# Mixing a half's aggregation between the tiles of the next fetch

## The chip, the cores and the metric

One core of one Trainium2 chip runs the kernel. The metric is the device time of the whole program in microseconds. TensorE is called PE, VectorE DVE, ScalarE ACT, GpSimd POOL and SyncE SP.

## The reference, cut to what matters

A relational graph layer over 3125 nodes of 64 values and 103125 edges, which come sorted by destination; each edge has one of 16 relations with its own 64 x 64 matrix. Every destination sums its sources' rows, each times its relation's matrix; then follow the residual and a layer norm.

```python
h = feat[src]
def step(m, rw):
    r, w_r = rw
    mask = jnp.where(etypes == r, 1.0, 0.0).astype(h.dtype)
    m = m + mask[:, None] * (h @ w_r)
    return (m, None)
...
out = jax.ops.segment_sum(m, dst, num_segments=feat.shape[0])
...
x = _layernorm(x + _L0_gnn_ref(x, L0_gnn_weight, src, dst, edge_type_16), axis=-1)
```

## The kernel before, in words

The order of the sums is turned round: rows are first summed by (destination, relation), and each sum is multiplied by its relation's matrix once. Edges are cut into tiles of 128, 806 tiles in all; 13 tiles (`GT`) make a half, two halves (`u` = 0 and 1) a turn, and there are 31 turns, the middle ones in a loop whose body holds two. x is kept as three bf16 parts that add up to it (`SPLIT`), in SBUF as `xp` and in DRAM as `x_parts`.

A half goes through these steps.

- **Fetch, own tiles.** The rows of tiles 0 to 3 of a half (`OWN`) are fetched by PE: a one-hot matrix of the sources times `xp`, 25 matmuls of 192 columns for a tile (line 780). 17 of the 25 one-hot blocks come from DVE (`pick`, line 551), eight from ACT (`code`, line 437), both made from the narrowed source indices `src_h` (line 411). The results lie in three PSUM banks, two tiles a bank: half 0 uses banks 0 and 1, half 1 banks 2 and 0. ACT copies each pair of tiles to `rows` (`take_pair`, lines 447 and 448) and counts this in `own_rows`.
- **Fetch, gathered tiles.** Tiles 4 to 12 are gathered by POOL, one indirect DMA a tile (line 368), from `x_parts` to `rows`. Ahead of gathers 0, 2, 4, 6 and 8 POOL asks how far PE has come (`keep_pace`): for the second, third and fourth own tile of the same half (`own_done`), for the end of the other half's aggregation (`agg_ready`), and for the first own tile after that. The landing of the first six is counted in `rows_in`, of the last three in `late_in`.
- **Aggregation.** PE multiplies each tile's rows with a one-hot of (destination, relation) keys, three matmuls of 112 columns a tile, 39 a half (line 815), into two banks `agg[u]`. DVE makes that one-hot (`onehots`, line 617). The column at which a tile lands is read from registers (`window_starts`). ACT then takes the sums to `aggT` and clears the banks (`take_agg`, lines 423 and 415).
- **Relate.** Once a turn PE multiplies `aggT` with the weights (`relate`, line 828), ACT copies the result (`take_rel`), PE transposes it (`turn_rel`, line 835) and DVE adds it to the output (`add_rel`, line 634).

Each engine runs its own order, written out by hand in a function `turn`. PE's, from turn 1 on, is: the four own tiles of half 1 of this turn; relate of the turn before; the aggregation of half 0; the transpose; the four own tiles of half 0 of the next turn; the aggregation of half 1. ACT's and DVE's `turn` follow it: each half's picks are made while the half before is in work. `fetch_own` first waits for the half's picks and codes and for the copies of an earlier half that free its PSUM bank (`own_rows`, line 775); `aggregate` waits for the cleared banks, the one-hots, the copied own tiles, then ahead of tile 4 for `rows_in` and ahead of tile 10 for `late_in`.

Of the kernel before, what the change touches and what calls it, by code (L numbers as in the profile page):

```python
# [5 lines left out]
def gnn_resnorm(nc, x, src, dst, etype, weight, out):  # L6
# [20 lines left out]
    GT = 13  # L27
    OWN = (4, 4)
    LATE = GT - 3
# [51 lines left out]
    with ctx:  # L81
# [95 lines left out]
        gidx_ready, rows_in, late_in = sem2("gidx_ready"), sem2("rows_in"), sem2("late_in")  # L177
# [140 lines left out]
        def _(pool):  # L318
# [19 lines left out]
            def keep_pace(i, u, k):  # L338

                if is_first(i):  # L340
                    return
                if k in (0, 2, 4):
                    pool.wait_ge(own_done[u], own_turns(i, u) * OWN[u] + (2 + k // 2))
                elif k == 6 and u == 0:
                    pool.wait_ge(agg_ready[1], i)
                elif k == 6:
                    pool.wait_ge(agg_ready[0], i + 1)
                elif k == 8 and u == 0:
                    pool.wait_ge(own_done[1], own_turns(i, 1) * OWN[1] + 1)
                elif k == 8 and not is_last(i):  # L350
                    pool.wait_ge(own_done[0], own_turns(i + 1, 0) * OWN[0] + 1)
                else:
                    return
                pool.nop(nofuse=True)

            def fetch(i, u, odd):
                if not is_first(i):
                    pool.wait_ge(agg_ready[u], i)
                pool.wait_ge(gidx_ready[u], i + 1)
                pool.nop(nofuse=True)  # L360
                if not has_own(i, u):
                    for j in range(OWN[u]):
                        pool.indirect_dma_start(
                            rows[:, u, j, :], None, x_parts,
                            bass.IndirectOffsetOnAxis(ap=gidx[:, u, j:j + 1], axis=0)).then_inc(first_in, 16)
# [21 lines left out]
        def _(act):  # L387
# [98 lines left out]
            def turn(i, odd, more=True):  # L486
                if more and not is_first(i):
                    narrow_sources(i + 1, 0, not odd)
                if not is_first(i):
                    take_agg(i - 1, 1)  # L490
                if more and not is_first(i):
                    act_picks(i + 1, 0, 0, not odd)
                if has_own(i, 1):
                    take_pair(i, 1, 0, odd)
                if more and not is_first(i):
                    act_picks(i + 1, 0, 1, not odd)
                if has_own(i, 1):
                    take_pair(i, 1, 1, odd)
                if more:
                    act_picks(i + 1, 0, 2, not odd)  # L500
                if not is_first(i):
                    take_rel(i - 1)
                if more:
                    act_picks(i + 1, 0, 3, not odd)
                    group_indices(i + 1, 0)
                if more:
                    narrow_sources(i + 1, 1, not odd)
                take_agg(i, 0)
                if more:
                    act_picks(i + 1, 1, 0, not odd)  # L510
                    take_pair(i + 1, 0, 0, not odd)
                    act_picks(i + 1, 1, 1, not odd)
                    act_picks(i + 1, 1, 2, not odd)
                    take_pair(i + 1, 0, 1, not odd)
                    act_picks(i + 1, 1, 3, not odd)
                    group_indices(i + 1, 1)
            group_loop(act, turn, last=LAST)
            turn(LAST, False, more=False)
            take_agg(LAST, 1)
# [23 lines left out]
        def _(dve):  # L543
# [120 lines left out]
            def turn(i, odd, more=True):  # L664
                if is_first(i):
                    pass
                elif more:
                    picks(i + 1, 0, not odd)
                else:
                    dve.wait_ge(again_done[0], 1)  # L670
                    dve.wait_ge(again_done[1], 1)
                    take_mean(x_sb, x_mean, x_centered, NB)
                if not is_first(i):
                    onehots(i, 1)
                if not is_first(i):
                    add_rel(i - 1)
                if more:
                    picks(i + 1, 1, not odd)
                    onehots(i + 1, 0)
                else:  # L680
                    add_x()
                    add_rel(i)
# [74 lines left out]
        def _(pe):  # L757
# [10 lines left out]
            def fetch_own(i, u, odd):  # L768
# [9 lines left out]
                def product(h, b):  # L778
                    hot = pick[u][:, b, h * P:(h + 1) * P] if b < VPICK else code[u][:, b - VPICK, h * P:(h + 1) * P].bitcast(f8)
                    return nc.tensor.matmul(own_slot(u, h), hot,  # L780
                                            xp[:, b, 0:SPLIT, :].rearrange("p s d -> p (s d)"), start=(b == 0), stop=(b == NB - 1))
                for h in range(own_count(u, odd)):
                    if u == 1 and h == 2:
                        pe.wait_ge(own_rows[0], (i + 1) * 4)
                    for b in range(NB):
                        if is_first(i) and h == 0 and b < VPICK:
                            pe.wait_ge(pick_ready[u], b + 1)
                        elif is_first(i) and h == 0 and b == VPICK:
                            pe.wait_ge(act_pick_ready[u], 1)
                        last = product(h, b)  # L790
                    last.then_inc(own_done[u], 1)
# [6 lines left out]
            def aggregate(i, u, odd, at):  # L798

# [9 lines left out]
                for j in range(GT):  # L809
                    if j == OWN[u]:  # L810
                        pe.wait_ge(rows_in[u], (i + 1) * (16 * (LATE - OWN[u])))
                    if j == LATE:
                        pe.wait_ge(late_in[u], (i + 1) * (16 * (GT - LATE)))
                    for s in range(SPLIT):
                        last = nc.tensor.matmul(  # L815
# [3 lines left out]
                last.then_inc(agg_ready[u], 1)  # L819
# [18 lines left out]
            fetch_own(0, 0, False)  # L838
# [17 lines left out]
            def turn(i, odd, more=True):  # L856
                if has_own(i, 1):
                    fetch_own(i, 1, odd)
                if is_first(i):
                    pe.wait_ge(par_in, 16)  # L860
                    aggregate(i, 0, odd, window_starts(i, 0))
                    fetch_own(i + 1, 0, not odd)
                    aggregate(i, 1, odd, window_starts(i, 1))
                    pe.wait_ge(w_centered, 2)
                    return
                relate(i - 1)
                aggregate(i, 0, odd, window_starts(i, 0))
                turn_rel(i - 1)
                if more:
                    fetch_own(i + 1, 0, not odd)  # L870
                else:
                    transpose_x(0, 3)
                aggregate(i, 1, odd, window_starts(i, 1))
# [68 lines left out]
```

## Time and profile before

| | |
|---|---|
| runs | 1004.92, 1004.99, 1007.56 us (median 1004.99) |
| profiled execution | 1001.96 us, its span 999.7 us |
| mean granted TensorE clock | 0.906 of 2.4 GHz |
| PE busy | 808.9 us (81% of the span) |
| DVE, ACT, POOL busy | 605.7, 577.7, 540.4 us |
| gathers by POOL | 562 |

Durations are from the one profiled execution. A busy PE is not PE at its peak, since matmuls are pipelined and their ends are modelled. PE runs at one of two levels of clock, 1.2 and 2.4 GHz; the granted clock of a stretch is the mean of the two as a share of the higher. "issue" as a releaser means that the engine waited for nothing that the profile shows, "remote" that the release could not be matched to an instruction.

### The profile page before, as it was taken

What the parts mean: (1) busy time and instruction counts of PE and PEld (TensorE: products, weight loads), DVE (VectorE), ACT (ScalarE), POOL (GpSimd) and SP (SyncE); (2) the same over time, 40 slices, a digit from 0 to 9 for tenths busy, and PEclk for the clock granted to TensorE, in tenths of its full rate; (3) what the DMA queues carried; (4) which work ended last, traced back from release to release, by engine and by line L of the source; (5) the groups of instructions that cost most, each with busy time, mean ns of one, the idle gap of its engine ahead of it and who ended that gap; (6) DMA issues with size and microseconds to landing.
All of it is one profiled execution on the core that took longest, in us unless ns stands there. A gap on an engine that the chain in (4) does not pass through costs nothing.

```text
span 999.7 us, 26040 instructions
## 1 busy us (share of the span) xinstructions
PE 808.9 (81%) x9121; PEld 758.7 (76%) x9122; DVE 605.7 (61%) x2018; ACT 577.7 (58%) x1095; POOL 540.4 (54%) x576
## 2 busy tenths in 40 slices
PE   3397798888888878888889888888887798878885
PEld 3287787877877777877778778788786787877874
DVE  6675565674655756656657557566575564755634
ACT  6356565655565665656655655656555565655632
POOL 4745555555555555555555555555555554555550
PEclk9699988989998999899989898898999988989897
DMA  7212121121221221112212212212212121221111
GB/s 198 60 52 62 51 60 55 56 59 50 58 61 48 62 60 48 58 52 61 57 51 58 61 55 56 61 47 58 61 47 61 47 61 55 53 58 47 37 40 42
DMA packets 29422, 57.96 MB, mean 58 GB/s; under 512 B 11416, under 2 KB 11666, under 8 KB 29402
## 3 DMA queue, kind: packets, MB, share of 16 engines
q0 software_dynamic: 17984, 36.87, 13.7%
q1 hardware_dynamic: 11264, 20.41, 7.2%
q10 hardware_dynamic: 154, 0.42, 0.1%
q8 instruction: 13, 0.21, 0.1%
q14 instruction: 7, 0.06, 0.0%
HBM read 55.25 MB, written 2.40 MB: 58 GB/s over the span
## 4 chain that ended last, share of the span: by engine, by line
PE 67%; issue 14%; another core or an unknown queue 8%; ACT 7%; DVE 2%; DMA 1%; ACTq 0%; POOL 0%; DVEq 0%; POOLq 0%
PE own L780 51%; PE agg L815 11%; ACT code L437 5%; PE rel L828 4%; ACT rows L448 1%; DMA x_sb<-in_x 1%; PE rel L835 0%; PE own L925 0%; DVE outT L659 0%; ACT rows L447 0%; DMA rows<-x_parts,gidx 0%; DVE onehot L617 0%; DVE x_sb L693 0%; DVE xp L570 0%
## 5 line engine op out<-in xcount | busy, mean ns | idle before, releaser
L368 POOL DMA_INDIRECT rows<-x_parts,gidx x558 | 530.8, 951 | 433.5 <-PE own L780 149.3
L780 PE MATMUL own<-xp,pick 125*128 125x192 bf16 x4148 | 438.0, 263 | 64.1 <-issue 47.2
L551 DVE TENSOR_SCALAR pick<-src_h,node 125x516 bf16<-125x516 f16 x1037 | 408.9, 473 | 117.2 <-ACT src_h L411 113.0
L780 PEld LDWEIGHTS own<-xp,pick 125*128 125x128 bf16 x4148 | 380.9, 105 | 90.6 <-issue 80.6
L437 ACT ACTIVATE code<-src_h,node_off 125x516 uint8<-125x516 f16 x488 | 323.0, 721 | 12.4 <-remote 10.8
L447 ACT ACTIVATE rows<-own 128x384 bf16<-128x384 f32 x122 | 59.9, 491 | 294.3 <-remote 161.1
L815 PE MATMUL agg<-onehot,rows 128*128 128x112 bf16 x2418 | 157.3, 222 | 86.7 <-issue 68.5
L780 PE MATMUL own<-xp,code 125*128 125x192 bf16 x1952 | 218.6, 257 | 5.8 <-issue 4.8
L815 PEld LDWEIGHTS agg<-onehot,rows 128*128 128x128 bf16 x2418 | 136.2, 103 | 103.2 <-issue 101.2
L780 PEld LDWEIGHTS own<-xp,code 125*128 125x128 fp8e4 x1952 | 177.2, 103 | 9.7 <-issue 6.5
L634 DVE TENSOR_TENSOR outT<-outT,rel 64x32 f32 x124 | 22.3, 180 | 252.1 <-PE rel L835 177.4
L617 DVE TENSOR_SCALAR onehot<-ramp,krel 128x112 bf16<-128x112 bf16 x806 | 148.9, 262 | 4.8 <-ACT krel L482 4.8
L423 ACT ACTIVATE aggT<-agg 64x512 f32<-64x512 f32 x124 | 73.0, 589 | 63.7 <-remote 48.5
L828 PE MATMUL rel<-w_pair,aggT 128*128 128x64 f32 x496 | 62.8, 277 | 6.3 <-issue 6.3
L415 ACT ACTIVATE agg<-zeros 128x1024 f32<-128x1024 bf16 x64 | 65.8, 1028 | 2.0
L828 PEld LDWEIGHTS rel<-w_pair,aggT 128*128 128x128 f32 x496 | 60.3, 196 | 6.4 <-issue 6.4
L411 ACT ACTIVATE src_h<-src_b 125x516 f16<-125x516 int32 x61 | 38.2, 627 | 0.0
L448 ACT ACTIVATE rows<-own 128x128 bf16<-128x128 f32 x122 | 33.1, 271 | 0.0
L455 ACT ACTIVATE rel_rows<-rel 128x64 f32<-128x64 f32 x31 | 6.9, 222 | 23.9 <-remote 21.0
L835 PE MATMUL rel<-ident,rel_rows 128*64 128x128 f32 x31 | 9.4, 302 | 4.8 <-ACT rel_rows L455 4.0
L403 ACT ACTIVATE gidx<-idx 128x13 int32 (+1 forms) x62 | 13.0, 210 | 0.0
L760 PE MATMUL own<-ident,src_f 62*128 62x62 f32 x13 | 1.6, 313 | 12.9 <-DVE src_f L572 12.9
(67 smaller groups left out, 85.0 us busy)
## 6 DMA issues: line engine op xcount, KB each, us to landing
src_b<-in_src SPq DMA_DIRECT2D x61, 258.0 KB
rows<-x_parts,gidx POOLq DMA_INDIRECT x562
x_parts<-xp SPq DMA_DIRECT2D x1, 728.0 KB
x_parts<-xp SPq DMA_DIRECT2D x1, 672.0 KB
out<-x_sb SPq DMA_DIRECT2D x2, 224.0 KB
x_sb<-in_x ACTq DMA_DIRECT2D x1, 364.0 KB
x_sb<-in_x SPq DMA_DIRECT2D x1, 336.0 KB
src_i<-in_src SPq DMA_DIRECT2D x1, 312.0 KB
```

Of the source, the lines that this page charges most:

```text
L368: pool.indirect_dma_start(rows[:, u, j, :], None, x_parts, bass.IndirectOffsetOnAxis(ap=gidx[:, u, j:j + 1], axis=0)).then_inc(rows_in[u] ...
L411: act.activation(src_h[u][:, :, 0:w], src_b[u][0:NP, 0:CUT * w].rearrange("p (c w) -> p c w", c=CUT), ACT.Copy, bias=-float(MID)).then_inc ...
L415: act.activation(agg[u][:, :, :], zeros[:, :].rearrange("p (h k) -> p h k", h=2), ACT.Copy).then_inc(agg_copied[u], 1)
L423: act.activation(aggT[q * D:(q + 1) * D, :, u, :], agg[u][q * D:(q + 1) * D, :, :].rearrange("d h (n r two) -> d r (h n) two", r=RQ, two=2 ...
L437: last = act.activation(code[u][:, b, 0:CUT * w].rearrange("p (c w) -> p c w", c=CUT), src_h[u][:, :, 0:w], ACT.Abs_reciprocal_sqrt, bias= ...
L447: act.activation(rows[:, u, 2 * k:2 * k + n, 0:SPLIT * D], pair[:, 0:n, 0:SPLIT * D], ACT.Copy, scale=1.0 / PICK).then_inc(own_rows[u], 1)
L448: act.activation(rows[:, u, 2 * k:2 * k + n, SPLIT * D:RP * D], pair[:, 0:n, 0:D], ACT.Copy, scale=1.0 / PICK).then_inc(own_rows[u], 1)
L551: v.tensor_scalar(pick[u][:, b, 0:CUT * cut_width(u, odd)], src_h[u][:, :, 0:cut_width(u, odd)], node[:, b:b + 1], PICK, ALU.is_equal, ALU ...
L617: last = v.tensor_scalar(onehot[:, u, j, :], ramp[:, :, 0:R], krel[:, bass.ds(i * (2 * GT) + (u * GT + j), 1)], None, ALU.is_equal)
L780: return nc.tensor.matmul(own_slot(u, h), hot, xp[:, b, 0:SPLIT, :].rearrange("p s d -> p (s d)"), start=(b == 0), stop=(b == NB - 1))
L815: last = nc.tensor.matmul(agg[u][:, int(j >= HALF[1]), bass.ds(at[j], KEYS)], rows[:, u, j, s * D:(s + 2) * D], onehot[:, u, j, :], start= ...
L828: last = nc.tensor.matmul(rel[:, 0:D], aggT[:, q, :, :].rearrange("d u n -> d (u n)"), w_pair[:, q, :], start=(q == 0), stop=(q == RQ - 1))
```

## The change: what it does

PE's fetch and aggregation, so far one after the other, are cut into pieces and mixed. A new function `slot(i, u)` stands for each half: the aggregation of tiles 0 to 3 of half u, then own tile 0 of the same half of the next turn; the aggregation of tiles 4 to 6, own tile 1; (in half 0 relate of the turn before); tiles 7 to 9, own tile 2; tiles 10 to 12, own tile 3; (in half 0 the transpose). Half 1's fetch thus moves from the turn that uses it to the turn before.

Landings are counted for three gathers at a time in `rows_in`, a new `mid_in` and `late_in`. POOL's questions are put to the own tiles of the other half's slot: gathers 0, 2 and 4 wait for its tiles 0, 1 and 2, gather 6 for its aggregation, gather 8 for tile 0 of the half's own slot. ACT and DVE get new orders to match: ACT copies the second pair of a half and takes its sums a slot later than before, and makes each half's eight codes in two blocks; DVE's `add_rel` comes a turn later. In turn 0 two of the first four gathers of half 1 wait for the second own tile.

```diff
-    LATE = GT - 3
+    MIDDLE, LATE = GT - 6, GT - 3
...
-                if k in (0, 2, 4):
-                    pool.wait_ge(own_done[u], own_turns(i, u) * OWN[u] + (2 + k // 2))
+                if k % 2 == 1:
+                    return
+                if k < 6 and u == 1 and not is_last(i):
+                    pool.wait_ge(own_done[0], own_turns(i + 1, 0) * OWN[0] + (1 + k // 2))
+                elif k == 6 and u == 1:
+                    pool.wait_ge(agg_ready[0], i + 1)
+                elif k == 8 and u == 1 and not is_last(i):
+                    pool.wait_ge(own_done[1], own_turns(i + 1, 1) * OWN[1] + 1)
+                elif k < 6 and u == 0:
+                    pool.wait_ge(own_done[1], own_turns(i, 1) * OWN[1] + (1 + k // 2))
                 elif k == 6 and u == 0:
                     pool.wait_ge(agg_ready[1], i)
-                elif k == 6:
-                    pool.wait_ge(agg_ready[0], i + 1)
-                elif k == 8 and u == 0:
-                    pool.wait_ge(own_done[1], own_turns(i, 1) * OWN[1] + 1)
-                elif k == 8 and not is_last(i):
+                elif k == 8 and u == 0 and not is_last(i):
                     pool.wait_ge(own_done[0], own_turns(i + 1, 0) * OWN[0] + 1)
...
-                        bass.IndirectOffsetOnAxis(ap=gidx[:, u, j:j + 1], axis=0)).then_inc(rows_in[u] if j < LATE else late_in[u], 16)
+                        bass.IndirectOffsetOnAxis(ap=gidx[:, u, j:j + 1], axis=0)).then_inc((rows_in[u], mid_in[u], late_in[u])[(j - OWN[u]) // 3], 16)
```

ACT's new order, in its `turn`:

```diff
+                if not is_first(i):
+                    if more:
+                        narrow_sources(i + 1, 0, not odd)
+                    take_pair(i, 0, 1, odd)
+                    take_agg(i - 1, 0)
+                    if more:
+                        act_picks(i + 1, 0, 0, not odd)
+                        act_picks(i + 1, 0, 1, not odd)
                     take_pair(i, 1, 0, odd)
                 if more:
                     act_picks(i + 1, 0, 2, not odd)
+                    act_picks(i + 1, 0, 3, not odd)
+                if not is_first(i):
+                    group_indices(i, 1)
+                if more:
+                    narrow_sources(i + 1, 1, not odd)
+                if not is_first(i):
+                    take_pair(i, 1, 1, odd)
+                    take_agg(i - 1, 1)
+                if more:
+                    act_picks(i + 1, 1, 0, not odd)
+                    act_picks(i + 1, 1, 1, not odd)
+                    take_pair(i + 1, 0, 0, not odd)
+                    act_picks(i + 1, 1, 2, not odd)
+                    act_picks(i + 1, 1, 3, not odd)
                 if not is_first(i):
                     take_rel(i - 1)
                 if more:
                     group_indices(i + 1, 0)
```

PE's new order:

```diff
+            def slot(i, u, more):
+                at = window_starts(i, u)
+                may_aggregate(i, u)
+                aggregate(i, u, at, 0, OWN[u])
+                if more:
+                    may_fetch(i + 1, u)
+                    own_tile(i + 1, u, 0)
+                aggregate(i, u, at, OWN[u], MIDDLE)
+                if more:
+                    own_tile(i + 1, u, 1)
+                if u == 0 and not is_first(i):
+                    relate(i - 1)
+                aggregate(i, u, at, MIDDLE, LATE)
+                if more:
+                    own_tile(i + 1, u, 2)
+                aggregate(i, u, at, LATE, GT)
+                if more:
+                    own_tile(i + 1, u, 3)
+                if u == 0 and not is_first(i):
+                    turn_rel(i - 1)
```

`may_fetch`, `own_tile` and `may_aggregate` are the old `fetch_own` and the head of the old `aggregate`, with the same waits; `aggregate` waits for a landing ahead of tiles 4, 7 and 10.

## Rows read from the trace of the kernel before

**Rows 1.** The page: chain that ended last, share of the span by engine.
```profile
PE 67%; issue 14%; another core or an unknown queue 8%; ACT 7%; DVE 2%; DMA 1%; ACTq 0%; POOL 0%; DVEq 0%; POOLq 0%
```

**Rows 2.** The chain over one turn, 584 to 616: start us, us, what.
```profile
584.15 10.01 PE own L780 x100
594.16 1.76 PE rel L828 x16
595.92 1.87 PE agg L815 x38
...
600.29 10.06 PE own L780 x100
```

**Rows 3.** PE in order of time, same turn: start, us, line, count, [idle before, releaser].
```profile
598.12 0.21 PE L815 MATMUL agg<-onehot,rows 128*128 128x112 bf16 x1 [0.33 <-issue]
598.88 0.29 PE L835 MATMUL rel<-ident,rel_rows 128*64 128x128 f32 x1 [0.55 <-issue]
600.29 2.13 PE L780 MATMUL own<-xp,pick 125*128 125x192 bf16 x17 [1.12 <-issue]
...
606.07 1.57 PE L780 MATMUL own<-xp,pick 125*128 125x192 bf16 x17
...
608.13 1.57 PE L780 MATMUL own<-xp,pick 125*128 125x192 bf16 x17
...
610.20 0.76 PE L815 MATMUL agg<-onehot,rows 128*128 128x112 bf16 x12
611.32 0.21 PE L815 MATMUL agg<-onehot,rows 128*128 128x112 bf16 x1 [0.36 <-issue]
612.04 0.21 PE L815 MATMUL agg<-onehot,rows 128*128 128x112 bf16 x1 [0.51 <-issue]
612.77 1.39 PE L815 MATMUL agg<-onehot,rows 128*128 128x112 bf16 x25 [0.53 <-issue]
614.92 0.32 PE L780 MATMUL own<-xp,pick 125*128 125x192 bf16 x1 [0.75 <-issue]
```

**Rows 4.** Stretches of that turn: busy us of each engine (count), granted clock, DMA.
```profile
584.15:592.34 8.19, 8.19 (x80) 8.00 (x81) 7.66 (x23) 5.70 (x10) 4.88 (x6) 0.80 0.28 72
600.30:608.50 8.20, 8.20 (x80) 7.93 (x80) 7.29 (x21) 5.79 (x10) 4.05 (x5) 0.79 0.13 39
584.15:614.92 30.77, 26.62 (x296) 25.14 (x297) 18.73 (x64) 18.20 (x36) 16.91 (x19) 0.89 0.20 56
```

**Rows 5.** GpSimd in order of time: first and last gather of three runs of four.
```profile
582.74 0.95 POOL L368 DMA_INDIRECT rows<-x_parts,gidx  x1 [1.93 <-remote]
...
586.50 0.95 POOL L368 DMA_INDIRECT rows<-x_parts,gidx  x1 [0.31 <-issue]
...
594.52 0.95 POOL L368 DMA_INDIRECT rows<-x_parts,gidx  x1 [1.54 <-PE own L780]
...
598.28 0.95 POOL L368 DMA_INDIRECT rows<-x_parts,gidx  x1 [0.30 <-issue]
...
606.98 0.95 POOL L368 DMA_INDIRECT rows<-x_parts,gidx  x1 [1.58 <-PE own L780]
...
610.74 0.95 POOL L368 DMA_INDIRECT rows<-x_parts,gidx  x1 [0.30 <-issue]
```

**Rows 6.** ACT in order of time: copies of own tiles, same turn.
```profile
582.02 0.49 ACT L447 ACTIVATE rows<-own 128x384 bf16<-128x384 f32 x1 [3.52 <-remote]
582.41 0.27 ACT L448 ACTIVATE rows<-own 128x128 bf16<-128x128 f32 x1
...
594.20 0.49 ACT L447 ACTIVATE rows<-own 128x384 bf16<-128x384 f32 x1 [2.24 <-PE own L780]
...
612.94 0.49 ACT L447 ACTIVATE rows<-own 128x384 bf16<-128x384 f32 x1 [3.56 <-remote]
```

**Rows 7.** PE's waits, whole kernel: us in total, times, longest us.
```profile
PE own L780 <- ACT code L437: 15.2, 16, 1.3
...
PE agg L815 <- DMA rows<-x_parts,gidx: 1.3, 1, 1.3
```

More of the change, by code:

```diff
@@ L503, in turn @@
                 if more:
-                    act_picks(i + 1, 0, 3, not odd)
                     group_indices(i + 1, 0)
[L506 to L516, printed above, removed]
             group_loop(act, turn, last=LAST)
             turn(LAST, False, more=False)
+            take_agg(LAST, 0)
             take_agg(LAST, 1)
@@ L680, in turn @@
                 else:
+                    add_rel(i - 1)
                     add_x()
@@ L766, in _, with may_fetch @@
             edge_transposes(src_f, own[0:2], srcT_done)
-            def fetch_own(i, u, odd):
+            def may_fetch(i, u):
                 if not is_first(i):
@@ L777, in fetch_own, with own_tile @@
                     pe.wait_ge(own_rows[0], i * 4)
-                def product(h, b):
+            def own_tile(i, u, h):
+                if u == 1 and h == 2:
+                    pe.wait_ge(own_rows[0], (i + 1) * 4)
+                for b in range(NB):
+                    if is_first(i) and h == 0 and b < VPICK:
+                        pe.wait_ge(pick_ready[u], b + 1)
+                    elif is_first(i) and h == 0 and b == VPICK:
+                        pe.wait_ge(act_pick_ready[u], 1)
                     hot = pick[u][:, b, h * P:(h + 1) * P] if b < VPICK else code[u][:, b - VPICK, h * P:(h + 1) * P].bitcast(f8)
-                    return nc.tensor.matmul(own_slot(u, h), hot,
+                    last = nc.tensor.matmul(own_slot(u, h), hot,
                                             xp[:, b, 0:SPLIT, :].rearrange("p s d -> p (s d)"), start=(b == 0), stop=(b == NB - 1))
[L782 to L791, printed above, removed]
+                last.then_inc(own_done[u], 1)
             def window_starts(i, u):
@@ L808, in aggregate @@
                     pe.wait_ge(first_in, 16 * OWN[u])
[L809 to L813, printed above, removed]
+            def aggregate(i, u, at, first, last):
+                landed = {OWN[u]: rows_in[u], MIDDLE: mid_in[u], LATE: late_in[u]}
+                for j in range(first, last):
+                    if j in landed:
+                        pe.wait_ge(landed[j], (i + 1) * 48)
                     for s in range(SPLIT):
-                        last = nc.tensor.matmul(
+                        ins = nc.tensor.matmul(
                             agg[u][:, int(j >= HALF[1]), bass.ds(at[j], KEYS)],
@@ L837, in _ @@
             pe.wait_ge(idx_done, 2)
-            fetch_own(0, 0, False)
+            may_fetch(0, 0)
+            for h in range(OWN[0]):
+                own_tile(0, 0, h)
             pe.wait_ge(krel_cast, 1)
@@ L856, in turn @@
             def turn(i, odd, more=True):
-                if has_own(i, 1):
-                    fetch_own(i, 1, odd)
                 if is_first(i):
                     pe.wait_ge(par_in, 16)
-                    aggregate(i, 0, odd, window_starts(i, 0))
-                    fetch_own(i + 1, 0, not odd)
-                    aggregate(i, 1, odd, window_starts(i, 1))
-                    pe.wait_ge(w_centered, 2)
[L865 to L873, printed above, removed]
+                slot(i, 0, more)
+                if not more:
+                    transpose_x(0, 3)
+                slot(i, 1, more)
+                if is_first(i):
+                    pe.wait_ge(w_centered, 2)
                 if not more:
```

25 lines of the change are left out of this document (10 added, 15 removed).

## The prediction

> **What bounds the kernel now.** The chain of work that ended last comes first: two thirds of it is PE, and 14% is "issue", PE standing with nothing named that it waits for [rows 1]. So the question is what PE's time in one turn is made of, and I read the same chain over one turn, 584.15 to 614.92 us [rows 2]. The reader is to see the work there: twice a fetch of four own tiles, one relate, an aggregation. PE's instructions in order of time show what stands between [rows 3]. Two stops: up to 600.29 and up to 612.77 PE issues only single matmuls between idle stretches; the idle parts are 2.00 us (0.33 + 0.55 + 1.12) and 1.40 us (0.36 + 0.51 + 0.53). And one idle stretch of 0.75 us before the next half 1's fetch at 614.92: a wait for the picks, put down to ACT's `code` 16 times in the kernel, 15.2 us in all [rows 7].
>
> Full clock gives one own tile in 608.13 - 606.07 = 2.06 us [rows 3], so four are 8.24 us, while the chain has 10.01 and 10.06 us for them [rows 2]. The difference, 1.77 and 1.82 us, is clock: the stretches by stage show 0.80 and 0.79 granted in the two fetches, part of each at 1.2 GHz, behind a stop or a wait [rows 4].
>
> So a turn of 30.77 us is: own tiles 16.48, relate 1.76, two aggregations of 1.92 (1.87 for 38 matmuls, and the 39th), transpose 0.29, together 22.37 us of work; and 8.40 us lost: stops 3.40, half clock 3.59, the wait for `code` 0.75, edges and single matmuls 0.66. There are 29 such turns (1 to 29 of 0 to 30).
>
> Last, GpSimd's order, to see what goes with a stop [rows 5]. Four gathers 1.25 us apart start at 594.52 to 598.28; the stop ends at 600.29, 2.0 us after the last start. Four start at 606.98 to 610.74; the stop ends at 612.77, again 2.0 us after. A run of four at 582.74 to 586.50 has no stop: PE stood until 584.15 and then ran at half clock. I read this as: a run of four or more gathers while PE issues at full clock holds PE up until the run's last gather is through. What does it physically the trace does not show; that the ends fit is all that it shows. ACT is held with it: the copy of the last own tile starts at 612.94, although the chain has that tile's matmuls at an end at 600.29 + 10.06 = 610.35 [rows 2, 6]: a completion signalled 2.6 us late.
>
> **The change, part by part.**
>
> *The mixing itself.* No matmul is added or removed: 22.37 us of work stays. A boundary between own tile and aggregation costs nothing now (the aggregation at 610.20 has no idle time before it [rows 3]); I take nothing for the six more of them in a half.
>
> *Removed: the wait for `code`.* Half 1's fetch now stands in slot 1, and both sets of picks are made a slot ahead. ACT's work in a turn is 18.20 us [rows 4], 9.1 us a half, to be done between the end of one half's last own tile and the first own tile a slot later, at least 8.24 + 1.92 + 0.6 = 10.8 us: 1.7 us to spare. Gain 0.75 us a turn; bounds 0 (the wait comes back when ACT is signalled 2.6 us late) and 1.3, the longest of the 16 [rows 7].
>
> *Added: a wait for own_rows.* `may_fetch(i + 1, 0)` needs the pair that was finished at the end of the slot before (line 775's own_rows[1]); it shares a PSUM bank. Before, a relate and an aggregation, 1.76 + 1.92 us, lay between. Now it is 12 aggregation matmuls, some 0.6 us (12 of 0.049 us, 1.87 us by 38 [rows 2]). ACT's copy takes 0.39 us to the second part (582.41 against 582.02 at its start) and 0.27 us for that [rows 6], some 0.8 us with the signals: at least 0.2 us of standing in each turn, if the signal is prompt, as at 594.20 (0.04 us after the tiles' end at 584.15 + 10.01 = 594.16 [rows 2, 6]). If it is as late as at 582.02 and 612.94, which stand 3.52 and 3.56 us idle first, 2.6 us more: 2.8 us. Behind the waiting instruction stand PE's next tile, hence GpSimd's next three gathers (they ask for that tile) and ACT's next pair. In the new order the last tile follows the end of an aggregation, which lets two gathers go; late about once in three: 0.2 + 2.6/3, so I take 1.0 us.
>
> *Moved: GpSimd's questions.* 18 gathers a turn as before. In a slot three now go after tile 0 (k = 8, 0, 1), two after tile 1, two after tile 2, two once the aggregation is done. At 1.25 us each the three last 3.75 us, but tile 1 is done 2.06 + 0.45 us after tile 0, so five go in one run; tile 2's two and the aggregation's two, 0.45 us apart, make a run of four. That is two runs of four or more in each slot, four a turn, where now three do, one of them shadowed [rows 5]. By the reading above a run of five lets go 1.25 us later than a run of four, and PE has done no more before it. Bounds: no stops left (-3.40 - 3.59 = -7.0 us a turn) to four of them (+7.0 us). Because the half clock behind a stop shadows the run that follows, as at 582.74, I take two stops as now, one of them after a run of five; half of its 1.25 us is taken by the half clock that would have run then: +0.6 us.
> The Trainium skill ("SBUF — State Buffer", section "SBUF: two separate sides") says that engine ports and DMA ports are separate and that a DMA cannot be slowed by a compute operation, nor the reverse; by it no gather holds PE, this term is 0 or a gain, and the sum is that of the second rival below. The trace only shows that both stops end 2.0 us after the run's last gather.
>
> *Landing in threes.* PE waited for a landing once in the whole kernel, 1.3 us [rows 7]; so at most 1.3 us to gain. The last gather (k = 8) now starts after tile 0 and is needed after tile 2, two tiles and two pieces later (5.0 us): bounds 0 and 1.3 us a turn, the only such wait there is; I take 0, as the old order left the one wait only in the last turn, where nothing paces it.
>
> *DVE and the ends.* DVE's work is 18.73 us a turn [rows 4]; its waits are for aggregations that end 2.06 us earlier in the order than its picks: nothing. In the last turn nine gathers stand behind the end of the aggregation before, 9 x 1.25 us and three left over from the half before; half 1's tiles have been moved ahead of it. Both ends come out within 2 us of each other: nothing.
>
> Sum for a turn: -0.75 + 1.0 + 0.6 = +0.85 us; 29 x 0.85 = +25 us. The profiled execution took 1001.96 us, so 1027; the median of the runs shown stands 3.0 us above it, so 1030.
>
> **The rivals.**
>
> *Stops go.* Both stops begin in an aggregation [rows 3], where matmuls follow 0.05 us apart against 0.08 us in an own tile. If it is that dense block that meets the gathers, cutting it into pieces of nine or twelve takes away a stop or both. For one stop: (3.40 + 3.59)/2 = 3.5 us a turn, less 0.25 for the two waits: 29 x 3.25 = 94 us, 911. With both gone GpSimd is next: 18 x 1.25 = 22.5 us a turn and its waits, some 24 us, 29 x 6.8 = 196 us, 809. It decides from the point where no run catches 39 matmuls in a row. Against it: the length of the stop follows the gathers, and the new order bunches them more. The Trainium skill ("Perfetto Trace Analysis", section "Optimization Strategy") advises to interleave stretches that are bound by different engines; here the rows show PE as the bound in both stretches.
>
> *Only the waits are exchanged.* Stops and clock stay as they are, signals are prompt: -0.75 + 0.2 = -0.55 us a turn, 986 by the profile, 989. For it: same work, same number of gathers. Against it: the 2.6 us lateness is in two of three copies.
>
> *More stops.* Three a turn and a late signal at each own_rows wait: -0.75 + 2.8 + 1.7 + 0.6 = 4.35 us, 126 us at most; with some of it shadowed 2 to 4 us a turn, about 1090. For it: four runs a turn. Against it: half clock shadows.
>
> *No change to be measured*, the terms cancelling: 1005.
>
> **How the numbers follow.** Forecast (1008 to 1070): 0.45. Stops go (below 985): 0.17. Waits exchanged (985 to 1002): 0.14. More stops (1070 to 1130): 0.16. No change: 0.08. 0.3% (3 us) is about what a measurement of this kernel can tell from none. Faster 0.17 + 0.14 = 0.31, same 0.08, slower 0.45 + 0.16 = 0.61. The range leaves out the larger gains (below 940, 0.10) and the largest losses (above 1095, 0.08).
>
> **What would show it.** Right: in a turn of the new profile PE's idle before an own tile of half 0 ended by ACT's `rows`, about 1 us; no idle ended by `code`; two stops a turn, ending 2 us after a run's last gather; runs of four and five on GpSimd; granted clock about 0.9. Wrong: no stretch of single matmuls left and a clock near 1 (stops go); GpSimd without waits (it has become the bound); stops that no run of gathers goes with. What would make it wrong above all is that a stop's cause is PE's own density and not the gathers.

## The result and the profile after

The changed kernel takes 1113.79 us (median of 10 runs, 1108.65 to 1124.02) beside 1007.66 us for the kernel before (10 runs, 1000.69 to 1013.12): ratio 1.107 [1.102, 1.111]. Forecast were 1030 us and a range of 940 to 1095. Slower was right; the size was not, and the time lies above the range. The profiled execution takes 1107.14 us with a span of 1105.2; before it was 1001.96 and 999.7. So 105.5 us are to be found. The ratios here and below leave out profiled executions and those in a slower state that a few show, so they are not quite quotients of the medians.

The chain that ended last, by engine, in the profile after (the row that answers to [rows 1]):

```profile
PE 37%; another core or an unknown queue 26%; ACT 19%; issue 12%; DVE 1%; POOL 1%; DMA 1%; ACTq 1%; DVEq 0%; POOLq 0%
```

PE fell from 67% to 37%. ScalarE (19%) and "another core or an unknown queue" (26%) took its place; this kernel runs on one core, so the latter is a signal for which the profile finds no sender at that time. PE's busy time is the same (808.3 us, 808.9 before): the time is lost in waiting for signals, not in work.

How much falls to a turn is read from the transposes of `turn_rel`, one a turn: their count and the first and last start in 150 to 930 us. The kernel before:

```profile
L835 PE MATMUL rel<-ident,rel_rows x25: 269/273/421, 171.1 to 910.7; 128*64 128x128 f32 x25
```

The kernel after:

```profile
L866 PE MATMUL rel<-ident,rel_rows x23: 274/275/276, 157.1 to 911.0; 128*64 128x128 f32 x23
```

739.6 us for 24 turns are 30.82 us a turn; 753.9 us for 22 are 34.27. That is +3.45 us a turn where +0.85 was forecast; at that rate 29 turns make 100 of the 105.5 us, and 5.5 us are left for the two ends. I use this "turn" for every run below.

PE's waits over the whole kernel after (us in total, times, longest), to be held against [rows 7]:

```profile
PE own L798 <- issue: 105.4, 179, 2.9
PE own L798 <- ACT rows L456: 99.1, 21, 6.6
PE agg L823 <- issue: 49.0, 59, 1.9
...
PE agg L823 <- DMA rows<-x_parts,gidx: 0.6, 1, 0.6
...
PE own L798 <- ACT code L445: 0.4, 1, 0.4
```

The wait for `code` is gone (15.2 to 0.4 us), landing costs nothing, and a wait for ScalarE's copies has come, 99.1 us in 21 times: by itself almost all that is missing.

One turn, 556 to 590 us, PE in order of time (answers to [rows 3]):

```profile
563.05 1.45 PE L798 MATMUL own<-xp,pick 125*128 125x192 bf16 x14
564.99 0.42 PE L798 MATMUL own<-xp,pick 125*128 125x192 bf16 x3 [0.49 <-issue]
...
580.54 1.57 PE L798 MATMUL own<-xp,pick 125*128 125x192 bf16 x17
581.95 0.82 PE L798 MATMUL own<-xp,code 125*128 125x192 bf16 x8
583.28 0.76 PE L823 MATMUL agg<-onehot,rows 128*128 128x112 bf16 x12 [0.51 <-issue]
589.87 2.42 PE L798 MATMUL own<-xp,pick 125*128 125x192 bf16 x14 [5.82 <-ACT rows L456]
```

GpSimd's last run of gathers in that turn, first and last of six (answers to [rows 5]):

```profile
580.44 0.95 POOL L376 DMA_INDIRECT rows<-x_parts,gidx  x1 [1.65 <-PE own L798]
...
586.69 0.95 POOL L376 DMA_INDIRECT rows<-x_parts,gidx  x1 [0.30 <-issue]
```

ScalarE's copy of the pair (answers to [rows 6]):

```profile
589.15 0.49 ACT L455 ACTIVATE rows<-own 128x384 bf16<-128x384 f32 x1 [5.70 <-remote]
589.54 0.27 ACT L456 ACTIVATE rows<-own 128x128 bf16<-128x128 f32 x1
```

The last tile of the pair is issued by 582.77, and the twelve matmuls after it by 584.04. The copy starts at 589.15, 6.4 us after the tile and 2.46 us after the start of the last gather. PE stands from 584.04 to 589.87 for the copy of a tile whose matmuls the trace puts at an end 7.1 us earlier. VectorE, too, starts only at 589.15, idle for 5.30 us, so neither engine seems to have been told before.

The 21 waits follow this pattern. In the trace 13 of them stand behind a run of six gathers and take 5.7 to 6.6 us each, 76 us together; seven stand behind a run of four and take 2.8 to 3.9 us; one takes 0.25 us. In all but the last PE goes on 2.7 to 3.3 us after the start of the run's last gather.

The clock is not the reason: over the two spans it is 0.902 and 0.906, and in this turn it is 0.93 by the row below (length, then busy time of PE, its weight loads, VectorE, ScalarE and GpSimd, then clock, DMA share and GB/s), 0.89 in [rows 4].

```profile
556.00:590.20 34.20, 24.41 (x298) 22.21 (x299) 19.46 (x67) 19.04 (x37) 17.03 (x18) 0.93 0.17 50
```

### The profile page after: what moved, and what is told of

Its sections match the earlier page's. It is cut to its first block, busy times and chain, and to the rows that moved or that the text cites. A ratio compares the mean times of both kernels' runs of the same rounds, so it can differ in the third digit from the quotient of the medians.

```text
span 1105.2 us, 25981 instructions
## 1 busy us (share of the span) xinstructions
PE 808.3 (73%) x9121; PEld 746.6 (68%) x9122; DVE 609.4 (55%) x2018; ACT 582.5 (53%) x1095; POOL 540.1 (49%) x576
## 4 chain that ended last, share of the span: by engine, by line
PE 37%; another core or an unknown queue 26%; ACT 19%; issue 12%; DVE 1%; POOL 1%; DMA 1%; ACTq 1%; DVEq 0%; POOLq 0%
PE own L798 29%; ACT code L445 13%; PE agg L823 6%; PE rel L859 2%; ACT aggT L431 2%; ACT rows L456 2%; POOL rows L376 1%; ACT src_h L419 1%; DMA x_sb<-in_x 1%; PE own L949 0%; ACT rows L455 0%; DVE outT L667 0%; ACT gidx L411 0%; DMA rows<-x_parts,gidx 0%
## 5 line engine op out<-in xcount | busy, mean ns | idle before, releaser
L798 PE MATMUL own<-xp,pick 125*128 125x192 bf16 x4148 | 442.5, 262 | 162.3 <-ACT rows L456 99.1
L798 PEld LDWEIGHTS own<-xp,pick 125*128 125x128 bf16 x4148 | 373.0, 104 | 186.5 <-issue 99.7
L445 ACT ACTIVATE code<-src_h,node_off 125x516 uint8<-125x516 f16 x488 | 313.5, 717 | 11.4 <-remote 9.8
L455 ACT ACTIVATE rows<-own 128x384 bf16<-128x384 f32 x122 | 59.9, 491 | 418.9 <-remote 318.6
L798 PE MATMUL own<-xp,code 125*128 125x192 bf16 x1952 | 226.3, 256 | 46.3 <-issue 45.1
L823 PE MATMUL agg<-onehot,rows 128*128 128x112 bf16 x2418 | 175.2, 221 | 61.4 <-issue 49.0
L798 PEld LDWEIGHTS own<-xp,code 125*128 125x128 fp8e4 x1952 | 174.7, 102 | 62.1 <-issue 59.7
L823 PEld LDWEIGHTS agg<-onehot,rows 128*128 128x128 bf16 x2418 | 147.4, 103 | 81.0 <-issue 77.5
L859 PE MATMUL rel<-w_pair,aggT 128*128 128x64 f32 x496 | 59.7, 273 | 0.3 <-issue 0.3
L859 PEld LDWEIGHTS rel<-w_pair,aggT 128*128 128x128 f32 x496 | 57.8, 192 | 0.4 <-issue 0.4
```

What stands on the lines that cost most here:

```text
L445: last = act.activation(code[u][:, b, 0:CUT * w].rearrange("p (c w) -> p c w", c=CUT), src_h[u][:, :, 0:w], ACT.Abs_reciprocal_sqrt, bias= ...
L455: act.activation(rows[:, u, 2 * k:2 * k + n, 0:SPLIT * D], pair[:, 0:n, 0:SPLIT * D], ACT.Copy, scale=1.0 / PICK).then_inc(own_rows[u], 1)
L798: last = nc.tensor.matmul(own_slot(u, h), hot, xp[:, b, 0:SPLIT, :].rearrange("p s d -> p (s d)"), start=(b == 0), stop=(b == NB - 1))
L823: ins = nc.tensor.matmul(agg[u][:, int(j >= HALF[1]), bass.ds(at[j], KEYS)], rows[:, u, j, s * D:(s + 2) * D], onehot[:, u, j, :], start=( ...
L859: last = nc.tensor.matmul(rel[:, 0:D], aggT[:, q, :, :].rearrange("d u n -> d (u n)"), w_pair[:, q, :], start=(q == 0), stop=(q == RQ - 1))
```

## The experiments

Sixteen runs in four groups; each ratio is to runs of the kernel before on the same chip in the same group (991.56, 1003.32, 988.15 and 1004.9 us; 1007.66 in the group of the result). So the kernel before itself differs by 2% from group to group, which is some 0.5 us of a turn: ratios can be compared, spans and turns from different groups only roughly. The theories that the experiments are to tell apart are these. Theory A: the PSUM bank that half 1's second pair and the next half 0's first pair share. Theory B: long runs of gathers, wherever PE waits. Theory C: PE's own density.

**Free the bank.**

```
- return own[(2 * u + h // 2) % 3][:, c:c + SPLIT * D]          # banks 0, 1, 2, 0
+ return own[(0, 1, 2, 1)[2 * u + h // 2]][:, c:c + SPLIT * D]  # own_pair likewise
  # own_tile: the wait stands ahead of tile 2 of half 0, no longer in may_fetch
+ if u == 0 and h == 2: pe.wait_ge(own_rows[1], own_turns(i, 1) * 4)
```

> The changed kernel, with only the second pair of half 1 moved out of the PSUM bank that the first pair of the next half 0 uses: pairs now sit in banks 0, 1, 2, 1 and the wait for ScalarE's copy of that pair (own_rows) stands two own tiles later. Theory A (the shared bank is the cause: PE asks for its bank 12 aggregation matmuls after it filled it, and ScalarE hears of the filled tiles late): the 99.1 us that PE stood for the copies at line 456 go, all but a few, and 1107 us falls to about 1010 (1000 to 1030). Theory B (PE would stand in any case while gathers run back to back; the bank only gives the place where it stands): the 99 us come back as stops inside own tiles, put down to issue, and the time stays at 1085 to 1110. In between (1030 to 1085), both have a share, read from PE's waits: own after ACT rows against own after issue.

Measured: 1021.47 us, ratio 1.0285 [1.0231, 1.0338], where the shared bank had 1.107. The bank costs 0.078 of the kernel before, some 79 us (the spans, 1024.2 and 1105.2, differ by 81.0). The waits and the turn:

```profile
PE own L798 <- issue: 118.2, 210, 1.2
PE agg L823 <- issue: 61.4, 75, 10.9
...
PE agg L823 <- DMA rows<-x_parts,gidx: 4.4, 2, 2.2
```

```profile
L866 PE MATMUL rel<-ident,rel_rows x24: 274/274/275, 179.1 to 906.8; 128*64 128x128 f32 x24
```

31.64 us a turn: of +3.45 us, 2.63 were the bank (2.7 by the ratios), and all of the wait for `rows` is gone from the list. Theory A holds for most of it. Standing by issue grew by 25 us (154.4 to 179.6 us); 10.9 of them are one wait at the start, which the profile of the changed kernel puts down to VectorE's one-hots (11.8 us), so some 14 us came back, which is theory B's part.

**Long runs alone**, in the old order of PE:

```
- pool.wait_ge(own_done[u], own_turns(i, u) * OWN[u] + (2 + k // 2))
+ pool.wait_ge(own_done[u], own_turns(i, u) * OWN[u] + (1 + k // 2))
```

> The kernel before, PE's order untouched, with one change on GpSimd: gathers 1, 3 and 5 of a half ask for one own tile fewer (1, 2, 3 where it was 2, 3, 4), so runs of gathers grow to five and four as in the changed kernel. Theory A (the shared bank with little cover is the cause, and only the changed order of PE lacks cover): 1000 to 1015 us, and PE's standing by issue stays at about 127 us. Theory B (longer runs alone lengthen the stops): 20 to 60 us more, 1025 to 1070 us, with PE's standing by issue at 150 to 190 us. Theory C (the stops come from the density of PE's own instructions, not from the gathers): no change, 1000 to 1012 us, and the stops stand at the same places in the own tiles, whatever gathers run.

Measured: 1032.31 us, ratio 1.0388 [1.0328, 1.0449]. PE's standing by issue:

```profile
PE own L780 <- issue: 97.7, 157, 1.9
PE agg L815 <- issue: 53.5, 76, 1.2
PE rel L828 <- issue: 10.6, 12, 1.1
```

161.8 us where it was 126.8 (68.5 + 52.0 + 6.3). Nothing of PE's order was touched, so B is a cause of its own, and theory C, by which nothing should have changed, falls.

**The changed order with shorter runs**, first without, then with the freed bank:

```
- own_turns(...) * OWN[...] + (1 + k // 2)      # both lines, k < 6
+ own_turns(...) * OWN[...] + (2 + k // 2)
```

> The changed kernel with GpSimd's first three questions of a half asking for one own tile more (2, 3, 4 where it was 1, 2, 3): the runs of five and four fall back to shorter ones, PE's order and its banks stay. Theory A (the bank): the wait for own_rows stays where the run of gathers ahead of it stays, and the time falls little, 1080 to 1110 us. Theory B (length of the runs): signals come sooner, the own_rows wait shrinks to 30 us or less and the stops with it, 1010 to 1050 us.

> Both edits on the changed kernel: half 1's second pair in bank 1, and GpSimd's first three questions one own tile later. Theory A: like the first edit alone, 1000 to 1030 us. Theory B: the second edit does most, 1000 to 1040 us, and at least 30 us below the first edit alone. If the aggregation mixed in between has a gain of its own once neither stands in its way, this ends below the kernel before, 975 to 1000 us.

Measured: 1036.27 us, ratio 1.0446 [1.0368, 1.0524], and 1044.49 us, 1.0532 [1.0462, 1.0603]. With the shared bank and later questions:

```profile
PE agg L823 <- issue: 78.7, 80, 9.7
PE own L798 <- issue: 44.9, 58, 1.2
PE agg L823 <- DMA rows<-x_parts,gidx: 30.1, 35, 3.9
PE own L798 <- ACT rows L456: 25.2, 23, 2.3
```

The wait at the bank is still taken 23 times, but is 25.2 us and not 99.1. In the trace all 23 stand behind runs of two or four gathers, none behind six, and take 0.3 to 2.3 us; PE goes on 2.3 to 3.0 us after the run's last gather starts. So the bank gives the place of the wait and the run of gathers its length; either edit takes most of it away. They don't add up: later questions let the gathers land late (30.1 us, 29.9 with the freed bank), and both together are worse than the bank alone, which neither theory had expected.

**Two thirds of the gathers left out**, in both orders; six of a half's nine gathered tiles keep the rows of the first turn:

```
  keep_pace(i, u, j - OWN[u])
+ if not is_first(i) and (j - OWN[u]) % 3 < 2:
+     continue
```

> The kernel before with only every third gather of a half issued after the first turn (3 of 9 per half; the other six tiles keep the rows gathered in the first turn, so this leaves out fetching them). If PE's stops come from runs of gathers: the 127 us that PE stands by issue and the 15 us for ScalarE's codes go, all but 30, and 1000 us falls to about 900 (870 to 930). If the stops come from the density of PE's own instructions: they stay where they are and the time stays over 980 us.

> The changed kernel with only every third gather issued after the first turn, as in the run beside it (the other tiles keep the rows of the first turn). If the 99 us at the shared bank need both, little cover and signals that gathers hold back: the own_rows wait falls to 15 us or less in all and the kernel ends within 12 us of the kernel before with a third of its gathers. If the cover of 12 matmuls is too short by itself, even with prompt signals: 0.5 to 1 us of wait a turn stay, 15 to 30 us in all, and the time is that much above it. If the mixing has a gain of its own, it ends below it.

Measured: 755.22 us, ratio 0.7527 [0.7471, 0.7583], and 773.06 us, 0.7693 [0.7627, 0.7759]. The old order's waits with a third of the gathers:

```profile
PE own L782 <- ACT code L439: 4.0, 16, 0.4
PE agg L817 <- issue: 2.7, 2, 1.5
```

The changed order's:

```profile
PE agg L825 <- issue: 7.8, 14, 0.6
```

and ScalarE's copies of own tiles in it (busy us, mean ns, idle before them and what ended it):

```profile
L457 ACT ACTIVATE rows<-own 128x384 bf16<-128x384 f32 x122 | 59.8, 490 | 142.2 <-PE own L800 136.5 <-issue 5.4
```

The same group in the changed kernel with all gathers:

```profile
L455 ACT ACTIVATE rows<-own 128x384 bf16<-128x384 f32 x122 | 59.9, 491 | 418.9 <-remote 318.6 <-PE own L798 100.1
```

318.6 us end there by "remote", a signal without a sender at that time; with a third of the gathers 0.3 us at most. No wait at the shared bank is left: twelve matmuls are cover enough when signals are prompt. So in that case the wait is even below the prediction's lower bound of 0.2 us a turn, and A needs B. The stops went, a gain far beyond the 100 us expected. The turns, old order and changed order:

```profile
L837 PE MATMUL rel<-ident,rel_rows x23: 272/273/273, 166.8 to 662.8; 128*64 128x128 f32 x23
```

```profile
L868 PE MATMUL rel<-ident,rel_rows x23: 274/274/274, 158.5 to 661.8; 128*64 128x128 f32 x23
```

496.0 us for 22 turns are 22.55 us, close to the 22.37 us of work that the prediction had counted. And with nothing to fill, mixing gains nothing: 503.3 us for 22, 22.88 us a turn, and 18 us more in all, not the 12 or less expected. About half of them are in the turns (29 x 0.33); 7.8 us are a longer wait for VectorE's one-hots at the start (22.3 us, 14.5 in the old order).

**What of a gather does it.** Plain transfers on SyncE in the place of those left out, then memsets on GpSimd:

```
+ for j in range(OWN[u], GT):                     # SyncE, after agg_ready[u]
+     if (j - OWN[u]) % 3 < 2:
+         sp.dma_start(rows[:, u, j, :], x_parts[j * P:(j + 1) * P, :])
...
+ pool.memset(scrap[:, :], 0.0)                   # GpSimd, second run
```

> The kernel before with a third of the gathers as in the first run here, and the other six tiles of a half loaded by plain transfers of the same 128 rows of 512 bytes on SyncE's queue (consecutive rows of x_parts, so the rows differ from the reference's). If it is GpSimd's gather instructions that hold PE's signals: within 15 us of the run with a third of the gathers. If it is the bytes or the descriptors on the DMA engines: back to 970 us or more.

> The kernel before with a third of its gathers, where each gather left out after the first turn is replaced by a GpSimd memset of 128x1024 bf16, which takes as long on GpSimd (0.95 us) (the six tiles of a half keep the rows of the first turn). If any GpSimd work holds PE's signals: the stops come back, 950 us or more. If only the gather does, by what it writes or starts: 750 to 775 us, and PE's standing by issue stays under 15 us.

Measured: 757.6 us (0.7557 [0.7500, 0.7614]) and 756.13 us (0.7643 [0.7618, 0.7668]). GpSimd with the memsets:

```profile
L376 POOL MEMSET scrap<- 128x1024 bf16 x360 | 344.0, 956 | 98.9 <-PE own L790 44.6 <-PE agg L825 32.9
L378 POOL DMA_INDIRECT rows<-x_parts,gidx x198 | 191.5, 967 | 86.4 <-issue 42.5 <-POOL scrap L376 31.6 <-DMA x_parts<-xp 11.6
```

GpSimd is as busy as with gathers, and PE's turn stays at 22.55 us (496.0 for 22, from 166.7 to 662.7); with the same bytes from SyncE it is 22.60 us (497.3 for 22). So what holds PE is gathers close behind one another, neither GpSimd's being busy nor the bytes (the plain transfers read consecutive rows; scattered reads by SyncE were not tried). The Trainium skill ("DMA: Bandwidth & Descriptors", section "SWDGE vs HWDGE vs iDMA") says that for a transfer issued by GpSimd software on that engine computes the descriptors and writes them to rings in SBUF, and that SyncE's are made by hardware. In these runs those that hold PE are issued by GpSimd; that the rings are the reason no run here shows.

**Spread or fix the beat**, on the changed order with the freed bank, two sets of `gidx`, and thirds filled again as they are aggregated:

```
- if k < 6 and u == 1 ...: own_done[0] ... + (1 + k // 2)   # and so on
+ tile = (3, 4, 4, 1, 1, 2, 2, 3, 3)[k]     # spread: k < 3 in own half, the rest in the next
+ tile = (3, 3, 3, 3, 1, 1, 1, 1, 1)[k]     # fixed beat: four, five
+ tile = (4, 4, 4, 4, 2, 2, 2, 2, 2)[k]     # the same, one tile later
```

> The changed kernel with the freed bank, and the gathers of a half spread evenly over two halves of PE's work: one question an own tile, each for two gathers (three where two halves meet), a third of the rows filled again once its own third is aggregated, and two sets of gather indices. If runs of five and four are what is left of the loss: standing by issue falls from 180 us to 120 or less, and the time from 1.0285 of the kernel before to 0.98 to 1.00 of it. If even short runs hold the signals so long that each question is answered late, runs fuse again or PE waits for landings: 1.02 or more.

> The changed kernel with the freed bank, two sets of gather indices, and only two questions a half: four gathers once own tile 3 of the same half is done, five once own tile 1 of the next half is done, so runs of four and five in a fixed beat. In the run with the freed bank the passes of two turns in which the runs were fives and fours without a break took 58.5 to 59.1 us, the others 60.4 to 69.7 us. If the broken beat is what is left of the loss: passes of 58 to 60 us, 960 to 990 us in all, below the kernel before (0.96 to 0.99). If long runs cost as such, as in the kernel before with questions one tile earlier: 1.02 to 1.04 of the kernel before.

> As the run beside it, with both questions one own tile later: four gathers after own tile 4, five after own tile 2 of the next half. If only the length of the runs counts: within 0.7% of it. If it counts which work of PE a run meets: the five now run beside own tiles 3 and 4 and the four beside the next half's first tiles, and the two differ by 1% or more.

Measured: 1009.19 us, ratio 1.0076 [1.0037, 1.0115]; 1007.84 us, 1.0205 [1.0166, 1.0244]; 1025.85 us, 1.0379 [1.0346, 1.0413]. The turn of the spread one:

```profile
L858 PE MATMUL rel<-ident,rel_rows x26: 274/274/275, 151.2 to 918.9; 128*64 128x128 f32 x26
```

767.7 us for 25 turns, 30.71 us, cannot be told from the 30.82 us before, as they are from different groups. By the ratios, 1.0076 beside 1.0285, the edits together take most of the rest of the loss away; 0.98 to 1.00 was expected, so the whole is not faster. That the gain is by fewer stops is not shown: PE's standing by issue over the kernel is 181.0 us (127.4 + 46.5 + 7.1, of which 10.8 are one wait at the start), not 120 or less. Nor are the gathers evenly spread: in GpSimd's rows from 150 to 900 us 61 of 145 runs still have four gathers or more, 78 of 116 with the freed bank alone. The fixed beat did not do what I expected of it: its turns take 30.93 us (150.7 to 923.9, 773.2 for 25), not 29 to 30. One tile later costs 1.7% more, and in both traces the runs are of four and five throughout, so it also counts which work of PE a run meets.

**Landing in six and three** instead of threes, with the freed bank:

```
- .then_inc((rows_in[u], mid_in[u], late_in[u])[(j - OWN[u]) // 3], 16)
+ .then_inc(rows_in[u] if j < LATE else late_in[u], 16)
```

> The changed kernel with the freed bank, and landing signalled as before, for six gathers and then three, where the changed kernel does it for three at a time. If the finer signal is worth little: within 0.7% of the run with the freed bank alone (1.0285 of the kernel before). If the first third would otherwise wait for the sixth gather: PE's wait for landed rows appears, 0.5 to 2 us a turn, 15 to 60 us in all (1.04 to 1.09).

Measured: 1027.13 us, 1.0372 [1.0294, 1.0451]. PE's wait for landed rows:

```profile
PE agg L823 <- DMA rows<-x_parts,gidx: 6.6, 6, 1.4
```

6.6 us instead of 4.4: not 15 or more. The ratio is 0.9% above that of the freed bank alone, a little over the 0.7% expected, but the intervals overlap, and its turn is 31.45 us (181.3 to 904.7, 723.4 for 23) beside 31.64; the finer signal is worth at most a little.

**A pause in place of questions**, after three and after four or five gathers, in the old order and in the mixed one with the freed bank and two sets of `gidx`, where each third still asks for one own tile:

```
- pool.wait_ge(own_done[u], ...)            # keep_pace's questions (old order: all)
+ if k in (0, 3, 6): pause(...)             # one memset of 0.95 us; or k in (0, 4)
```

> The kernel before, PE's order untouched; GpSimd asks PE nothing within a half, but pauses for one memset of 0.95 us ahead of every third gather. If GpSimd's late answers bound both kernels: a pass of two turns takes 36 gathers at 1.25 us and 12 pauses at about 1.25 us, 60 us where it was 61.7, and the time is 0.96 to 0.985 of the kernel before. If a pause of one memset is too short for PE's signals to come through: PE stands through runs that are in effect longer, 1.03 or more.

> The changed kernel with the freed bank and two sets of gather indices; each third of a half's gathers starts once its rows have been aggregated, with a pause of one memset ahead of it instead of a question. If late answers are what is left of the loss: like the run beside it or, as PE's work is spread more evenly, up to 2% better, 0.95 to 0.985. If PE runs dry in any run: 1.01 to 1.04, as with the freed bank alone.

> As the first run of these, with pauses ahead of the first and the fifth gather of a half only: runs of four and five. If late answers bound the kernels: 36 gathers and 8 pauses, 55 us a pass if PE keeps up, 0.92 to 0.97. If PE runs dry in runs of five: slower than with runs of three, 1.00 or more.

> The second run with pauses ahead of the first and the fifth gather of a half only. The same two theories: 0.91 to 0.97, or slower than with runs of three and over 1.00.

Measured: 1100.68 us (1.0948 [1.0896, 1.1000]); 1051.7 us (1.0482 [1.0417, 1.0547]); 1307.19 us (1.3000 [1.2934, 1.3066]); 1033.17 us (1.0276 [1.0230, 1.0321]). No pause made a kernel faster, so nothing here shows late answers to GpSimd as the bound. I read it so that a question makes GpSimd hold still until PE's signals are through, and that a fixed pause starts the next run before; that is not shown, the runs show only that the pause is worse. The worst case, fours and fives in the old order, its span with the mean granted clock and its stops:

```profile
core 0: 1308.2 us, clock 0.758
```

```profile
PE own L777 <- issue: 244.5, 478, 1.2
```

PE stands 478 times ahead of own tiles and runs about half the time at the lower of its two clocks, 1.2 GHz (0.758 as a mean of 1 and 0.5). In the mixed order fours and fives cost less than threes (1.0276 against 1.0482), which neither theory had expected; why was not tested.

## Why the prediction was wrong, step by step

*The wait for `code`.* Went, as forecast. The term was too large: 0.75 us was the wait of one turn, while the kernel had 15.2 us of it in 16 times [rows 7]; 14.8 us are gained, 0.51 a turn. The row at 614.92 was misread, too: its releaser is issue, so it is no wait for `code`.

*The wait for own_rows: this term failed.* The place, the shared bank and the cover of twelve matmuls were as told, but it was put at 1.0 us a turn, at most 2.8, "late about once in three". The waits are 99.1 us in 21, 3.4 us for each of 29 turns; freeing the bank gives 2.63 us a turn back, as part of the waiting returns as stops. Both factors were too small. The wait was taken 21 times and not about ten, although the prediction itself had seen the lateness in two of three copies. And the lateness was taken from [rows 6], where a run of four stood beside the tile: behind runs of four the waits are in fact 2.8 to 3.9 us, but 13 of the 21 stand behind a run of six and take 5.7 to 6.6. I had worked out runs of five and of four, did not carry even these into the lateness of the signal, and did not see that GpSimd's two gathers after tile 1, after tile 2 and after the aggregation would join to six when tile 1's signal comes late. In the turn shown six gathers in a row start at 580.44 to 586.69, and the signal came 2.46 us after the last of them. The price of a wait that hangs on a late signal is the rest of the run of gathers beside it; the row to take it from would have been a run of the new length.

*Stops.* +0.6 us a turn was forecast. With the bank free a turn is 0.82 us longer than before although the wait for `code` is gone: 0.82 + 0.51 = 1.33 us, within the bounds of 7 us on either side, but a difference between groups. Within the changed kernel itself PE's standing by issue in the turns measured is 108.9 us in 22 turns, 4.95 us a turn, beside 104.4 in 24, 4.35, before: 0.6 us more. By these two readings the term is 0.6 or 1.3 us; it did not fail. The old order with longer runs alone points to the same cause: 3.9% slower with PE's order as it was. In the trace from 556 to 590 us the stops of 1.25 us up to 566.42 and of 1.34 us up to 573.67 end 2.2 and 2.0 us after the last gather of a run of five and of four, as the prediction read it; two more of 0.5 us came that it did not have.

*Landing.* Nothing forecast, 0.6 us of waiting after and 1.3 before.

*The ends.* Nothing forecast, 5.5 us measured; what they are made of was not followed up.

The sum, with the freed bank as the divide: -0.51 + 2.63 + 1.33 = +3.45 us a turn, 100 us, and 5.5 at the ends. The rival "more stops", about 1090, had this mechanism, a late signal at each of these waits, and got 0.16. "Stops go" is refuted: cutting the aggregation into pieces took no stop away, as not the dense block but the gathers make them. That was the prediction's reading of what goes with a stop, and leaving out gathers confirmed it, against the doubt named at its end.

The rule of the Trainium skill weighed there ("SBUF — State Buffer", section "SBUF: two separate sides"), that transfers and compute do not slow each other, is borne out for the plain transfers (757.6 against 755.22 us). What the prediction took it to mean, that no gather holds PE, does not hold by the measurement: 1003.32 us with all gathers, 755.22 with a third. Whether they act on PE by way of SBUF at all, no run here shows.

Open stays what a gather does to PE: whether it holds back the signals of work that is done, or PE's supply of instructions as well. The runs tell when PE stands, not through what. No version here that fetches all rows beats the kernel before.

## What to carry to other kernels

Before you move a wait, ask when its signal arrives, not when its work ends: two kernels with the same wait paid 99 and 25 us for it, by the run of gathers beside it (six or four; four or two). When engines are to be mixed, look for buffers (here one PSUM bank) that the old order had given a long way round; one index table gave back some 79 us, three quarters of the loss. And price the suspected cause by leaving it out before you re-order around it: with a third of the gathers one run showed that 248 us hang on the others, and the run beside it that the mixing had nothing to fill.

## What the hardware showed that was not expected

- Gathers cost far more than PE's visible stops by issue (126.8 us): leaving out 360 of 558 took 248 us, 0.69 us each, while six plain transfers of 128 rows a half in their place cost 2.4 us in all, within the noise, and memsets of the same length leave the turn at 22.55 us.
- Single gathers go without a stop: with 198 of them PE's turn is 22.55 us, with no standing by issue in the turns, and the granted clock is 0.979 over the span (0.906 before). Part of the price of a stop is the stretch at 1.2 GHz behind it: PE's busy time falls from 25.87 us a turn to 22.39 (620.90 us in 24, 492.56 in 22; clock 0.92 and 1.00 there), which is 3.5 of the 8.3 us by which a turn is shorter.
- A fixed pause of one memset after four or five gathers is worse than questions by 30% (clock 0.758), and after three by 9.5%.
